# Causal mask of the attention: a VectorE add in PSUM in place of a bf16 matmul

## What was changed

VectorE adds the mask, held in float32, to the diagonal block in place in PSUM, signals a semaphore to itself, waits for it and takes the row maximum as before. The bf16 matmul goes, and so do the three copies that made its operands (one of them, `ident_r`, had no reader) and TensorE's wait for them. The mask's tile moves from the end of SBUF to the kept constants.

```diff
-        ident_r = keep.tile("ident_r", [P, P], F32R)
-        ident_b = keep.tile("ident_b", [P, P], BF16)
-        causal = SbufPlan(nc, top - 4 * P, top).tile("causal", [P, P])
-        causal_b = keep.tile("causal_b", [P, P], BF16)
+        causal = keep.tile("causal", [P, P])
...
-            e.wait_ge(consts_cast, 2)
...
-                    diagonal = b + w == width
                     mm = product(e, acc[:, 0:w], [
                         (cut(q[h % 2], slice(None), slice(i * P, (i + 1) * P)),
-                         cut(kT[h % 2], slice(None), slice(b, b + w)))], last=not diagonal)
-                    if diagonal:
-                        mm = e.matmul(acc[:, w - P:w], ident_b[:], causal_b[:], start=False, stop=True)
+                         cut(kT[h % 2], slice(None), slice(b, b + w)))])
...
-                nc.vector.tensor_reduce(neg_max[:, h, i:i + 1],
-                                        psum[:, 2 * (n % 2):2 * (n % 2) + 2].rearrange("p a b -> p (a b)")[:, 0:(i + 1) * P],
+                row = psum[:, 2 * (n % 2):2 * (n % 2) + 2].rearrange("p a b -> p (a b)")
+                diagonal = row[:, i * P:(i + 1) * P]
+                nc.vector.tensor_tensor(diagonal, diagonal, causal[:], ALU.add).then_inc(masked, 1)
+                e.wait_ge(masked, n + 1)
+                nc.vector.tensor_reduce(neg_max[:, h, i:i + 1], row[:, 0:(i + 1) * P],
                                         AX_X, ALU.max, negate=True).then_inc(max_done, 1)
...
-            nc.vector.tensor_copy(ident_r[:], ident[:]).then_inc(consts_cast, 1)
-            nc.vector.tensor_copy(ident_b[:], ident[:]).then_inc(consts_cast, 1)
-            nc.vector.tensor_copy(causal_b[:], causal[:]).then_inc(consts_cast, 1)
```

More of the change, by code:

```diff
@@ L239, in hybrid_block @@
         group_made = sem("group_made")
-        consts_cast = sem("consts_cast")
+        masked = sem("masked")
         out_stored = sem("out_stored")
```

## The program it belongs to

```python
logits = jnp.einsum('bhtd,bhds->bhts', q, k) * scale
mask = jnp.triu(jnp.full((t, t), -jnp.inf, dtype=x.dtype), k=1)
weights = jax.nn.softmax(logits + mask, axis=-1)
out = jnp.einsum('bhts,bhsd->bhtd', weights, v)
```

## Where the time went without the edit

| | before |
|---|---|
| median time | 1002.54 us |
| the profiled execution: time, span | 1001.66 us, 999.9 us |
| TensorE busy | 839.0 us (84%) |
| VectorE busy | 712.2 us (71%) |
| ScalarE busy | 464.5 us (46%) |
| GpSimd busy | 522.1 us (52%) |
| mask matmul, chain that ended last | 1% of the span |

### Profiler output for the unedited kernel

The page is one execution under the profiler, slowest core; times in us unless marked ns, Lnnn a source line. Parts: engine busy times, 40 slices in busy tenths (PEclk is TensorE's granted clock), DMA queues, the critical chain, the costliest instruction groups (busy, mean ns, idle before and its releaser), DMA issues.

```text
span 999.9 us, 14795 instructions
## 1 busy us (share of the span) xinstructions
PE 839.0 (84%) x5200; PEld 649.6 (65%) x5200; DVE 712.2 (71%) x1210; ACT 464.5 (46%) x937; POOL 522.1 (52%) x547
## 2 busy tenths in 40 slices
PE   1987266566675788899989999999999999997897
PEld 1764222122242246788879999999999999996686
DVE  4887698899889987645577666666666666666642
ACT  2457245554543533201256565655555565654221
POOL 3331179998998855114264655556455555543100
PEclk9989778989788899989999999999999999999897
DMA  7446563223122203005711000101011111102000
GB/s 185 87 110 184 173 190 82 73 77 85 54 72 61 66 1 104 24 1 175 298 43 33 33 24 22 42 32 44 32 43 33 43 33 43 68 1 84 30 22 21
DMA packets 48280, 70.72 MB, mean 71 GB/s; under 512 B 12624, under 2 KB 32432, under 8 KB 47696
## 3 DMA queue, kind: packets, MB, share of 16 engines
q1 hardware_dynamic: 47632, 69.78, 23.6%
q10 hardware_dynamic: 576, 0.00, 0.0%
HBM read 55.97 MB, written 13.80 MB: 70 GB/s over the span
## 4 chain that ended last, share of the span: by engine, by line
PE 57%; DVE 8%; POOL 5%; issue 3%; ACT 2%; DVEq 0%; POOLq 0%; ACTq 0%
PE psum L285 16%; PE psum L286 15%; PE psum L287 15%; PE psum L852 6%; POOL drive L1771 3%; PE psum L700 2%; POOL pool_weighted L1759 1%; DVE state L1380 1%; DVE neg_max L1542 1%; PE psum L839 1%; DVE hid_lo L1509 1%; DVE oT_lo L1563 1%; ACT probs L1125 1%; DVE f_tanh L1464 1%; ACT oT_hi L1144 1%
## 5 line engine op out<-in xcount | busy, mean ns | idle before, releaser
L1678 POOL TENSOR_SCALAR probs<-probs,row_inv 128x128 f32<-128x128 f32 (+7 forms) x128 | 96.2, 752 | 183.1 <-DVE row_inv L1549 182.9
L700 PE MATMUL psum<-weighted,ident 128*128 128x512 f32 x172 | 108.8, 727 | 93.1 <-DVE weighted L1389 87.6
L1771 POOL TENSOR_TENSOR drive<-dtu,rows 128x512 f32<-128x512 f32 x128 | 161.6, 1293 | 21.6 <-DMA rows<-bc_dram 18.4
L1031 ACT ACTIVATE psum<-dt,aneg 128x512 f32<-128x512 f32 x128 | 88.3, 691 | 117.6 <-DVE state L1380 117.0
L700 PEld LDWEIGHTS psum<-weighted,ident 128*128 128x128 f32 x172 | 32.1, 219 | 164.5 <-DVE weighted L1389 143.4
L1138 ACT ACTIVATE pT_hi<-psum 128x512 fp32r<-128x512 f32 (+1 forms) x192 | 87.3, 490 | 104.2 <-PE psum L852 103.9
L1557 DVE TENSOR_TENSOR pT_lo<-psum,pT_hi 128x512 fp32r<-128x512 f32 (+1 forms) x192 | 100.4, 551 | 11.5 <-ACT pT_hi L1138 10.1
L1125 ACT ACTIVATE probs<-psum,neg_max 128x128 f32<-128x128 f32 (+7 forms) x128 | 95.0, 743 | 21.6 <-DVE neg_max L1542 18.6
L1542 DVE TENSOR_REDUCE neg_max<-psum 128x1 f32<-128x128 f32 (+7 forms) x128 | 95.4, 746 | 9.1 <-PE psum L839 9.1
L852 PE MATMUL psum<-ident,probs 128*128 128x128 f32 x576 | 85.4, 275 | 6.4 <-DVE pT_lo L1557 5.7
L285 PE MATMUL psum<-pT_hi,v_hi 128*128 128x256 f32 x320 | 89.1, 278 | 1.6 <-DVE pT_lo L1557 1.6
(11 more groups left out here) (175 smaller groups left out, 2313.7 us busy)
## 6 DMA issues: line engine op xcount, KB each, us to landing
rows<-bc_dram SPq DMA_DIRECT2D x32, 512.0 KB, 4.8
xn<-q_dram SPq DMA_DIRECT2D x16, 512.0 KB, 4.4
wq_raw<-in_L_attn_b_Wq SPq DMA_DIRECT2D x8, 512.0 KB, 3.7
q_dram<-qstage SPq DMA_DIRECT2D x1, 4096.0 KB, 12.6
q_dram<-qstage SPq DMA_DIRECT2D x1, 3072.0 KB, 12.7
idx<-in_L_ffn_gate_idx SPq DMA_DIRECT2D x16, 172.0 KB, 6.0
idx<-in_L_ffn_up_idx SPq DMA_DIRECT2D x16, 172.0 KB, 3.8
wgu_hi<-wgu_dram SPq DMA_DIRECT2D x2, 1376.0 KB, 9.7
```

The costliest lines, as they stand in the source:

```text
L700: e.matmul(psum[:, c], ident[:], src, start=s % NS == 0, stop=s % NS == NS - 1).then_inc(y_added, 1)
L1031: nc.scalar.activation(decay[j % 2], dt[:, c, half * HALF:(half + 1) * HALF], ACT.Exp, scale=aneg[:, c, s % NS:s % NS + 1]).then_inc(decay ...
L1678: nc.gpsimd.tensor_scalar(pr, pr, row_inv[:, h, i:i + 1], 0.0, ALU.mult, ALU.add).then_inc(normed, 1)
L1771: nc.gpsimd.tensor_tensor(drive[j % 4], dtu[:, c, half * HALF:(half + 1) * HALF], b_row[s % 3], ALU.mult).then_inc(drive_done, 1)
```

## A guess before measuring

The prediction took TensorE to bound the attention's 128 score rows. From 1002.5 us it subtracted 7.7 for the removed matmuls and added 2 for stalls behind VectorE's add, giving 997 us, range 990 to 1005.

## On the chip

Change in run time: +0.96%.

The kernel after takes 1010.21 us (median of 11 runs, 1005.32 to 1015.59) against 1000.49 us of the kernel before on the same chip, a ratio of 1.0096 (95% interval 1.0076 to 1.0116). The forecast was 997 us, with a range of 990 to 1005. The profiled execution took 1008.01 us, 1006.2 us of span, against 1001.66 and 999.9 us.

The account below looks back on a forecast made before the run.

Parts of the forecast that it names:

- The removal: TensorE, attention: one bf16 mask matmul less per score row, about 0.06 us each, times 128 is 7.7 us gained.
- The add's own time: VectorE, each score row: one 128x128 add from PSUM, estimated 0.35 us with handoff, 45 us in all.
- short stalls in the widest rows: TensorE waiting on later pT_lo: about 0.1 us in one row of eight, as much again elsewhere, 2 us in all.
- about 0.4 us of slack behind pT_lo: Next row's first four transposes need only the first pT_lo subtraction; their slack was put close to the add's delay.
- TensorE's pace: Attention held by TensorE, busy 49.86 of 50.00 us at full clock in 800 to 850 us.
- The other side named in the forecast: Later maximum, subtraction and reciprocal leave TensorE waiting 0.15 us every row: 19 us against 7.7, 1014 us; over 1% slower 0.11.

## Afterwards

### Why the prediction was wrong

- **The removal was priced right.** The mask matmul was put at 0.06 us of TensorE's queue in each of the 128 score rows, 7.7 us. With the mask left out and nothing in its place the kernel took 994.81 us against 1001.63 us, by the ratio of the two 0.86% less (0.57% to 1.15%), or 8.6 us. With the change, the even heads, in which O projections go between the rows, went from 26.05 to 25.67 us for 8 rows.
- **The add's own time was priced right.** It was put at 0.35 us a row, and VectorE at 39 of 50 us busy in the stretch from 800 to 850 us; the add takes 0.29 us, the maximum starts 0.32 us behind its start, and VectorE is busy for 37.72 of 50 us.
- **The step that failed** is the cost of the delay: "short stalls in the widest rows", 2 us in all. With the matmul kept and an add of zeros put ahead of the maximum, the add cost 12 us (7 to 17); with the matmul gone, the kernel with the add took 1010.21 us and the one with no mask at all 994.81, about 15 us less. The 2 us came from one edge of one row: the first transposes of the next row had about 0.4 us of slack behind pT_lo (the low part of the transposed probabilities, which VectorE makes), close to the delay. That takes a delay as something that each row meets afresh. The main cause of the slowdown is that the delay returns: the row maximum is a link of a loop through two engines that work in order. The maximum releases ScalarE's exponential; behind that ScalarE makes the high part of V; VectorE subtracts it to make the low part; and only behind that stands the next row's add. Whatever goes in front of the maximum is paid again in the next row, until TensorE's lead of two rows is used up.
- **The rows of before could have shown it.** In the kernel before, the widest row's maximum ran from 805.50 to 806.72, and behind it came (timelines of ScalarE and of VectorE):

```profile
806.75 1.12 ACT L1125 ACTIVATE probs<-psum,neg_max 128x1024 f32<-128x1024 f32 x1
...
807.86 0.59 ACT L1118 ACTIVATE v_hi<-psum 128x512 fp32r<-128x512 f32 x1
...
808.48 0.69 DVE L1537 TENSOR_TENSOR v_lo<-psum,v_hi 128x512 fp32r<-128x512 f32 x1 [0.84 <-ACT v_hi L1118]
...
809.16 0.27 DVE L1542 TENSOR_REDUCE neg_max<-psum 128x1 f32<-128x128 f32 x1
```

From maximum to maximum that is 3.66 us, without a pause in the loop. With the change the same gap is 3.98 us, longer by 0.32 us, the distance that the add puts before the maximum. TensorE was 99.7% busy at the time; that it carried these rows because others let the loop catch up is a reading, which fits that the maximum at 805.50 itself began after 0.18 us of waiting for TensorE. In the odd heads, which have V projections, the gaps behind the maxima of blocks 3 to 7 grew from 16.42 to 17.64 us and the others shrank from 11.04 to 10.70, which gives the 0.88 us by which such a head got longer. The forecast took TensorE's pace from one stretch of the middle of the attention; in the first head the chain of waits already lay mostly on VectorE and ScalarE, and that head grew by 3.0 us.
- **The numbers that settle it.** An add of the same size from PSUM, with the same semaphore but written to SBUF, put behind the maximum, cost nothing (1000.69 us against 1001.63, with the matmul kept); an add in place ahead of it cost 1.2% (1015.92 us, matmul kept as well). And the changed kernel with two low parts of V taken out of the loop, the add left in place, fell from 1010.21 to 1002.87 us. Neither VectorE's 31 us of added work nor a later pT_lo by itself is the cause.
- **Why the removal didn't pay there.** Where the loop sets the pace, a matmul less on TensorE is worth little: 0.12 us in a head with V projections (28.47 us with both the matmul and the add, 28.35 with the add alone), against 0.44 us in a head with O projections (26.11 and 25.67), where VectorE adds the result without ScalarE in between and the loop is shorter.
- **The other side named in the forecast** was 0.15 us of waiting in every row, 1014 us. Its size was nearly right; its place wasn't, since the loss lies in the first head and in the heads with V, while the heads with O got faster. Slower by over 1% got a chance of 0.11, and slower at all deserved more. That the measured 0.96% falls within the 1% either way, which had 0.72, is luck: the sign and the reason were others.

The Trainium skill, in Perfetto Trace Analysis, Optimization Strategy, advises to take the gaps of the engine that should be saturated and to find what each waits for. Here the trace agrees as a first step: in the kernel after, a 0.84 us gap of TensorE ends on pT_lo. But the run that made pT_lo later and left the maximum alone lost nothing, so the search had to go on through the exponential and the V parts, back to the maximum.

Not all of the first head's 3.0 us is the loop. The gaps behind the maxima of blocks 4 to 7 grew by 0.33 to 0.35 us each, 1.35 us in all, as the loop would have it. But 1.42 us came in one gap, behind the maximum of block 2 (3.33 to 4.75 us), where six matmuls of the K projection took TensorE 2.71 us instead of 1.46, at a lower clock, as the last section shows. So about 1.2 us of the 3.0 are the clock's in this trace; whether the add brought that clock about isn't shown.

### What to carry to other kernels

Before an operation goes to an engine with time to spare, follow the path from its place in one iteration to the same place in the next, through every engine that it passes and in each one's program order, and compare that loop's length with the pace of the bottleneck. An engine that is 67% busy can stand in a loop that has no slack at all, and a bottleneck that is 99.7% busy can hide it by its lead. The slack of the first consumer tells only what one late row costs; if the loop is full, put the work behind the operation that feeds the loop, or take another link out of it.

### What the runs showed of the hardware

In the traces of the kernels with the add in front of the maximum, TensorE ran part of the attention's start at a lower clock. Busy time by stretch (window, its length, busy us of PE, PEld, DVE, ACT and POOL, then PEclk, the granted clock), kernel before:

```profile
495.00:500.00 5.00, 4.43 (x24) 3.44 (x24) 2.76 (x9) 2.74 (x9) 1.46 (x3) 1.00 0.76 244
...
510.00:515.00 5.00, 2.73 (x23) 2.31 (x22) 4.08 (x10) 3.26 (x8) 2.69 (x4) 1.00 0.00 0
515.00:520.00 5.00, 4.47 (x38) 4.16 (x37) 3.87 (x10) 3.23 (x9) 2.79 (x3) 1.00 0.31 75
```

kernel after:

```profile
495.00:500.00 5.00, 4.00 (x12) 3.07 (x13) 2.26 (x9) 2.17 (x8) 0.86 (x2) 0.67 0.83 274
...
505.00:510.00 5.00, 3.19 (x20) 2.40 (x18) 3.90 (x9) 2.52 (x6) 3.44 (x5) 1.00 0.01 3
510.00:515.00 5.00, 4.58 (x21) 4.23 (x22) 3.93 (x10) 2.91 (x7) 3.40 (x4) 0.66 0.00 0
```

and with the matmul and the add:

```profile
515.00:520.00 5.00, 2.85 (x21) 2.27 (x19) 4.39 (x9) 2.33 (x5) 3.58 (x5) 0.99 0.01 3
520.00:525.00 5.00, 4.20 (x20) 4.23 (x21) 3.20 (x10) 2.63 (x6) 2.82 (x3) 0.50 0.00 0
```

After a stretch in which TensorE was busy for 3.19 or 2.85 of 5 us, the granted clock averaged 0.66, between the two levels, or 0.50, which is 1.2 GHz throughout. But the kernel before was busy for 2.73 of 5 us and kept 2.4 GHz in the next stretch and in all of its first head, so these rows don't show what makes the clock fall, nor that the add does.

What a lower clock cost is read from the gaps between maxima. It cost time where TensorE was on the chain of waits: between 495 and 500 us about 1.2 us, on the six matmuls named above; and with the matmul and the add, the gap behind the second head's first maximum, at 522.06 us, was 6.16 us, against 3.38 in the kernel after, where the clock was full there. Where VectorE and ScalarE held the chain it cost nothing: the gap behind the maximum of block 6 in the first head was 4.05 us in the kernel after, in the stretch at 0.66, and 4.05 us with the matmul and the add, at the full clock. Each of these is one trace; whether the lower clock comes in every run of the changed kernel isn't shown.
